# Graph-network layer with an on-chip sort of 212,500 edges: rows that carry their node, parts of 72 and 32 rounds, counts by the Sign function

### Which function is being tuned?

```python
row = src                                   # 212,500 edges, unsorted, 12,500 nodes
seg_sum = segment_sum(edge_attr, row)       # [12500, 32]
seg_max = segment_max(edge_attr, row)
cnt = segment_sum(ones, row)
seg_mean = seg_sum / maximum(cnt, 1.0)
seg_max = where(cnt > 0, seg_max, 0.0)
h = concatenate([seg_sum, seg_max, seg_mean, u[0]], axis=1)
h = relu(h @ W1 + b1) @ W2 + b2
out = layernorm(x + h)                      # [12500, 64]
```

### Which lines change?

The first part has 72 rounds (1,152 columns) and the second 32 (512 columns). A sorted row has a 33rd float, its node number, which ScalarE writes behind the loaded features; GpSimd waits for that too. The masks of the scans come from comparing neighbouring rows' node numbers, in chunks of 128 rows (the second part in pieces of 64, 128, 128, 128, 64); the marks by matmul are gone. Part one is counted in units of 5 quads of columns: VectorE builds all 5 low one-hots and 3 high ones, and ScalarE applies Sign to the other 8 high columns, whose sums are turned to counts by a difference of neighbours. Part two is counted in the last 64 rounds of part one, two quads a round, instead of four. A node that crosses from one partition to the next has its fixed row stored in a block of 128 spare rows by one plain DMA. The gathers have buffers of their own and are not released by ScalarE's copies. 26 trial DMAs of GpSimd at the start are taken out.

```diff
+    PRS = [72, 32]
+    PR = PRS[0]
+    R = [n * J * K for n in PRS]
+    COL0 = [0, R[0]]
+    assert sum(PRS) == ROUNDS
+    W = F + 1
+    ROWS = [P * r for r in R]
...
+    UQ, HQ = 5, 3
+    SQ = UQ - HQ
+    CU = R[0] // (UQ * K)
+    LQ = R[0] // K - CU * UQ
+    assert 0 < LQ <= HQ
+    UF = CU + 1
+    CB = R[1] // (2 * K)
+    CB0 = PR - CB
...
+    CH = 128
+    CP = 3
+    NCA = R[0] // CH
+    SHARE = [5, 5, 5, 5, 6, 6]
...
+    PARTS = [64, 128, 128, 128, 64]
...
-    trials = [128, 128, 128, 127, 127, 125, 125, 126, 124, 120, 120, 112, 112, 96, 64, 64, 32, 20, 16, 16]
-    wide = [128, 128, 64, 64, 16, 16]
...
+            def store_fix(ph):
+                sp.wait_ge(s_fo, ph + 1)
+                sp.dma_start(scan_dram[ph][SPARE[ph]:ZROW[ph], :], fixo[:]).then_inc(s_fs, 16)
...
+                g.wait_ge(s_id, J * i + j + 1)
                 g.wait_ge(s_pos, J * i + j + 1)
                 g.nop(nofuse=True)
                 for k in range(tiles):
                     g.indirect_dma_start(rows_dram[ph], bass.IndirectOffsetOnAxis(pos[0:parts, j, k:k + 1], 0),
                                          feat[0:parts, j, k, :], None).then_inc(s_scat[j], 16)
...
-            def fix_write(ph):
-                g.wait_ge(s_fo, ph + 1)
-                g.indirect_dma_start(scan_dram[ph], bass.IndirectOffsetOnAxis(fixi[:, ph:ph + 1], 0),
-                                     fixo[:], None).then_inc(s_fs, 16)
-            rounds(PR, FIX0)
+            rounds(0, PR, 0)
+            rounds(PR, ROUNDS - 1, 1)
             fix_read(0)
-            rounds(FIX0, FIX0 + 6)
-            fix_write(0)
-            rounds(FIX0 + 6, ROUNDS - 1)
...
-            gather(0, 0, 0, ga, s_ga, s_h0, None)
-            gather(1, 1, 0, ga, s_ga, s_h0, None)
-            with g.Fori(1, GP) as m:
-                gather(2 * m, 0, 0, ga, s_ga, s_h0, 2 * m - 1)
-                gather(2 * m + 1, 1, 0, ga, s_ga, s_h0, 2 * m)
+            g.wait_ge(s_end, 2)
+            for t in range(NT):
+                g.indirect_dma_start(h0[:, t, :], None, scan_dram[0],
...
             fix_read(1)
-            fix_write(1)
...
+                g.indirect_dma_start(g1[:, t, :], None, scan_dram[1],
...
+            quads = keys[:, 1, 0:CU * UQ * K].rearrange("p (u q) -> p u q", u=CU)
+            nc.vector.tensor_scalar(negk[:], quads[:, :, HQ * K:UQ * K], -1.0, 0.5, ALU.mult, ALU.add).then_inc(s_nk, 1)
...
+                hots(cn_lo[:, b, 0:m, :, :], 0, P, c, m)
+                hots(cn_hi[:, b, 0:mh, :, :], 1, NT, c, mh).then_inc(s_oh1, 1)
...
+            nc.vector.tensor_copy(node[:, 0:R[0]], srck[:, 0:R[0]]).then_inc(s_node, 1)
+            with v.Fori(1, CU // 2) as i:
+                for b in range(2):
+                    count_unit(2 * i + b, b, UQ * K * (2 * i + b), UQ, HQ)
+            if CU % 2:
+                count_unit(CU - 1, 0, UQ * K * (CU - 1), UQ, HQ)
+            count_unit(CU, CU % 2, UQ * K * CU, LQ, LQ)
...
+                if ph == 0:
+                    v.wait_ge(s_cnt, UF)
+                    then(nc.vector.tensor_copy(tmpn[:], pS))
+                    then(nc.vector.tensor_tensor(quo[:, 1:NT], tmpn[:, 1:NT], tmpn[:, 0:NT - 1], ALU.subtract))
+                    then(nc.vector.tensor_tensor(quo[:, 0:1], tmpn[:, 0:1], tmpn[:, NT - 1:NT], ALU.add))
+                    then(nc.vector.scalar_tensor_tensor(out=cnt[:, 0, :], in0=quo[:], scalar=0.5, in1=pN,
+                                                        op0=ALU.mult, op1=ALU.add))
...
-            def flag_column(c, n, q, ph, b):
-                v.wait_ge(s_flag, n + 2 * q + 1 + ph * NQ * (NC + 2))
-                nc.vector.tensor_scalar(ohq[:, b, :], iota_b[:], first_q[:, bass.ds(c, 1)], None, ALU.is_equal)
-                nc.vector.tensor_scalar(ohr[:, b, :], iota16[:, 0:RQ], flat_r[:, bass.ds(n, 1)], None,
-                                        ALU.is_equal).then_inc(s_ohr, 1)
...
+            def chunk_opens(b):
+                then(nc.vector.tensor_copy(first[:], xs[:, b, 0, F:W]))
+                then(nc.vector.tensor_copy(lid[:], xs[:, b, 0, F:W]))
+                then(nc.vector.memset(lead[:], 0.0))
+            def chunk_masks(k, b, n):
+                ids = xs[:, b, 0:n, F]
+                nc.vector.tensor_tensor(pM[0][:, 1:n], ids[:, 1:n], ids[:, 0:n - 1], ALU.is_equal).then_inc(s_mask, 1)
+                nc.vector.tensor_tensor(pM[0][:, 0:1], ids[:, 0:1], lid[:], ALU.is_equal).then_inc(s_mask, 1)
+                v.wait_ge(s_mask, MASKS * k + 2)
+                nc.vector.tensor_scalar(pM[1][:, 0:n], pM[0][:, 0:n], 2.0, -1.0, ALU.mult, ALU.add).then_inc(s_mask, 1)
+                nc.vector.scalar_tensor_tensor(
+                    out=same[:, 0:n], in0=ids, scalar=first[:, 0:1], in1=ones[:, 0:n], op0=ALU.is_equal, op1=ALU.mult,
+                    accum_out=lp[:, b:b + 1]).then_inc(s_mask, 1)
+                nc.vector.tensor_copy(lid[:], xs[:, b, n - 1, F:W]).then_inc(s_mask, 1)
+                v.wait_ge(s_mask, MASKS * k + 4)
+                nc.vector.tensor_scalar(pM[1][:, 0:n], pM[1][:, 0:n], FLT_MAX, None, ALU.mult).then_inc(s_mask, 1)
+                nc.vector.tensor_tensor(lead[:], lead[:], lp[:, b:b + 1], ALU.add).then_inc(s_mask, 1)
+                v.wait_ge(s_mask, MASKS * (k + 1))
+            def scans(b, kind, features, n, opens):
                 for f in features:
+                    c = kind * F + f
                     last = nc.vector.tensor_tensor_scan(
-                        sc[:, b, :, kind * F + f], masks[kind], xs[:, b, :, f],
-                        sc[:, 1 - b, CH - 1, kind * F + f:kind * F + f + 1],
+                        sc[:, b, 0:n, c], pM[kind][:, 0:n], xs[:, b, 0:n, f],
+                        sc[:, 1 - b, opens, c:c + 1] if opens is not None else (0.0, -FLT_MAX)[kind],
                         (ALU.mult, ALU.min)[kind], (ALU.add, ALU.max)[kind])
...
+                    if count is not None and j == 1:
+                        n, b = count
+                        count_unit(UF + n, b, COL0[1] + 2 * K * n, 2, 2)
                     if scan is not None:
                         k, b, m, part = scan
-                        if part == 0 and j == 0:
+                        step = part * J + j
+                        kind, at_ = step // len(SHARE), step % len(SHARE)
+                        if step == 0:
                             v.wait_ge(s_xs[b], 16 * (m + 1))
-                        if j == 0 and part in (0, 2):
                             v.wait_ge(s_open, 1)
-                            v.wait_ge(s_half, 2 * k + 1 + part // 2)
-                            chunk_mask(k, part // 2)
-                        n = FP // J
-                        f0 = FP * (part % 2) + n * j
-                        done = scans(b, pM, part // 2, range(f0, f0 + n))
-                        if j == J - 1 and part % 2:
+                            chunk_masks(k, b, CH)
+                        if at_ == 0:
+                            v.wait_ge(s_half, 2 * k + 1 + kind)
+                        f0 = sum(SHARE[:at_])
+                        done = scans(b, kind, range(f0, f0 + SHARE[at_]), CH, CH - 1)
...
+                if c == 0:
+                    chunk_opens(b)
+                chunk_masks(k, b, n)
+                if c == NCB - 1:
+                    v.sem_inc(s_lid, 1)
+                v.wait_ge(s_so[b], 16 * (k // 2))
+                opens = PARTS[c - 1] - 1 if c else None
+                scans(b, 0, range(F), n, opens)
+                if c == NCB - 1:
+                    crosses(1)
+                scans(b, 1, range(F), n, opens).then_inc(s_sc, 1)
...
+                count_quads(b, range(HQ), pN)
+                t.wait_ge(s_sg, u + 1)
+                for q in range(SQ):
                     for k in range(K):
-                        last = mm(pN, cn_lo[:, j, :, k], cn_hi[:, j, :, k], start=False, stop=True,
+                        last = mm(pS, cn_lo[:, b, HQ + q, :, k], sg[:, b, K * q + k, :], start=False, stop=True,
...
-            def flags(n, b):
-                t.wait_ge(s_ohr, n + 1)
-                mm(pQ, ohq[:, b, :], ohr[:, b, :], start=False, stop=True, skip_group_check=True).then_inc(s_flag, 1)
...
+                mm(pX[:, 2, 0:1], shift[:], lid[:], start=True, stop=True).then_inc(s_sh, 1)
...
+            def write_nodes(s, j, i):
+                if not (isinstance(i, int) and i == 0):
+                    a.wait_ge(s_scat[j], 16 * K * i)
+                act(feat[:, j, :, F], node[:, bass.ds(K * s, K)], ACT.Copy).then_inc(s_id, 1)
...
+            def signs(u, b, wait=True):
+                if wait:
+                    a.wait_ge(s_cnt, u - 1)
+                for n in range(SQ * K):
+                    last = act(sg[:, b, n, :], iota_b[:, 0:NT], ACT.Sign, bias=negk[:, bass.ds(u, 1), n])
+                last.then_inc(s_sg, 1)
...
-            def keep_rows(q, b, m):
-                a.wait_ge(s_g[b], 16 * G * (m + 1))
```

(188 more changed lines are left out.)

485 lines of the change are left out of this document (207 added, 278 removed).

### What does the profiler show before the change?

One profiled execution on the slowest core, in us unless ns is written; L12 is line 12 of the kernel. 1 busy time (PEld: TensorE's weight loads), 2 busy tenths in 40 slices (PEclk: granted clock), 3 DMA queues, 4 the chain that ended last, 5 costly groups with the idle time before them and its releaser, 6 DMA issues. The chain is left out here.

```text
span 2662.9 us, 55106 instructions
## 1 busy us (share of the span) xinstructions
PE 1845.1 (69%) x12740; PEld 1385.4 (52%) x12948; DVE 1579.6 (59%) x7547; ACT 1128.9 (42%) x3242; POOL 1917.4 (72%) x1907
## 2 busy tenths in 40 slices
PE   5877777777776778777777677677777778400087
PEld 4665565555555656666555555455555656300055
DVE  9966555555555444444767777778743233299646
ACT  6854444444444444444444444444444444200022
POOL 6167777777777777777777777777777777775175
PEclk9998878778788676676768878888766575555555
DMA  3001001001011010101222222221221111167322
GB/s 72 3 21 25 24 24 25 24 24 25 25 25 26 24 25 24 25 24 26 77 77 82 72 103 78 103 101 54 77 77 25 25 25 25 43 217 275 156 44 49
DMA packets 142474, 151.49 MB, mean 57 GB/s; under 512 B 51561, under 2 KB 134768, under 8 KB 138310
## 3 DMA queue, kind: packets, MB, share of 16 engines
q1 hardware_dynamic: 81926, 116.52, 12.7%
q0 software_dynamic: 60480, 34.35, 5.9%
HBM read 65.12 MB, written 85.58 MB: 57 GB/s over the span
## 5 line engine op out<-in xcount | busy, mean ns | idle before, releaser
L437 POOL DMA_INDIRECT sorted_rows<-feat,pos x1661 | 1673.4, 1007 | 567.3 <-issue 491.7
L962 PE MATMUL banks<-table,loTf 128*128 128x98 f32 x3328 | 897.5, 361 | 0.0
L962 PEld LDWEIGHTS banks<-table,loTf 128*128 128x128 f32 x3328 | 687.8, 256 | 0.2
L957 PE MATMUL banks<-oh_hi,oh_lo 128*128 128x98 bf16 x1664 | 442.5, 266 | 249.9 <-ACT table L1096 248.3
L1083 ACT ACTIVATE loT<-banks 128x512 bf16<-128x512 bf16 x416 | 248.4, 597 | 698.6 <-PE banks L936 696.1
L1096 ACT ACTIVATE table<-banks 128x98 f32<-128x98 f32 x1664 | 424.2, 255 | 156.6 <-PE banks L957 148.6
L619 DVE SCALAR_TENSOR_TENSOR picked<-banks,oh_hi 128x98 f32<-128x98 f32 x1664 | 329.2, 252 | 231.7 <-PE banks L963 225.3
L627 DVE CAST pos<-posf 128x4 int32<-128x4 f32 x416 | 74.9, 180 | 644.9 <-DMA sorted_rows<-feat,pos 638.0
L957 PEld LDWEIGHTS banks<-oh_hi,oh_lo 128*128 128x128 bf16 x1664 | 201.6, 121 | 472.3 <-ACT table L1096 464.9
L963 PE MATMUL banks<-oh_hi,earlier 128*128 128x98 bf16 x1664 | 442.6, 266 | 0.0
L1087 ACT ACTIVATE earlier<-banks 128x512 bf16<-128x512 f32 x416 | 248.4, 597 | 332.1 <-PE banks L946 331.7
(11 more groups left out here) (151 smaller groups left out, 1809.7 us busy)
## 6 DMA issues: line engine op xcount, KB each, us to landing
scanned_rows<-sc SPq DMA_DIRECT2D x16, 3328.0 KB, 10.5
xs<-sorted_rows SPq DMA_DIRECT2D x16, 1664.0 KB, 8.7
sorted_rows<-feat,pos POOLq DMA_INDIRECT x1661
feat<-in_edge_attr SPq DMA_DIRECT2D x415, 64.0 KB
out<-xs SPq DMA_DIRECT2D x13, 224.0 KB, 2.4
gs<-scanned_rows,ga POOLq DMA_INDIRECT x98, 6.5
gs<-scanned_rows,gb POOLq DMA_INDIRECT x98, 2.5
sc<-in_src SPq DMA_DIRECT2D x1, 416.0 KB, 3.2
```

The lines of the kernel that those rows point to most:

```text
L437: g.indirect_dma_start(rows_dram[ph], bass.IndirectOffsetOnAxis(pos[0:parts, j, k:k + 1], 0), feat[0:parts, j, k, :], None).then_inc(s_sca ...
L957: mm(C, oh_lo[:, j, :, k], oh_hi[:, j, :, k], start=False, stop=True, skip_group_check=True).then_inc(s_C, 1)
L962: mm(row, loTf[:, j % 2, k, :], table[:, k % 2, :], start=True, stop=False)
```

### How long did it take before?

| | |
|---|---|
| time, median of 3 runs | 2666.93 us (2664.41 to 2673.97) |
| profiled execution | 2665.0 us, span 2662.9 us |
| busy: TensorE / VectorE / ScalarE / GpSimd | 1845.1 / 1579.6 / 1128.9 / 1917.4 us |
| scatters of rows, line 437, GpSimd | 1,661, busy 1673.4 us, mean 1007 ns; idle before them 567.3 us, of it 491.7 us "issue" in 1,613 of the gaps |
| gathers of part two, line 479, GpSimd | 98, mean 961 ns; idle before them 31.5 us |
| masked scans, line 654, VectorE | 1,024, busy 348.0 us |
| marks, line 969, TensorE | 512 matmuls of 416 columns, 174.4 us |

### What was expected?

GpSimd's row of 1,661 indirect scatters was taken to bound the kernel, so only its start, pace and what follows it could move the end: +28 - 20 - 58 = -50 us, giving 2616 us, range 2580 to 2650.

### Did it help?

Run time went down by 2.9%.

| | before | after |
|---|---|---|
| time, median | 2667.49 us (2664.41 to 2673.97) | 2592.11 us (2588.91 to 2593.55) |
| ratio, 95% interval | | 0.9713 [0.9692, 0.9733] |
| span of the profiled execution | 2662.9 us | 2586.8 us |

A forecast was written before the change was run, and what follows sets the result against it.

The forecast's parts named there:

- +28, -20 and -58 us: Changes forecast for the first scatter's start, the scatters' pace and the stretch behind the last scatter; sum -50 us.
- the last stretch: From the first gather of part two to the end: the last 146 us were claimed to stay.
- The floor under it: Behind the last scatter: 98 gathers of part one, 123 us, put the fix some 128 us behind it.
- The gain was put at 58 us: Behind the last scatter: 512 rows scanned instead of 832, about 113 us against 168, with the gathers also there.
- The forecast's own figures (187 and 128): Microseconds from the last scatter to the start of the fix, before and after the change.
- Start: Counting ahead of the sort: 57 units of about 2.4 us, 137 us against 106; first scatter about 28 us later.
- the 3 us that the forecast took off: Ahead of the first scatter: 3 us less, as the second half of the keys is no longer split in step one.
- Pace: The row of scatters: median 967 ns, mean 1,007, excess 66 us in all; a third of it, 20 us, goes.
- The two reasons that the prediction gave: For quicker scatters, 20 us: marks go from all engines, and counting inside the sort covers 512 columns, not 832.
- The rival that the prediction named: Scatters of 33 words cost GpSimd 0.05 us more each: 1,661 x 0.05 = 83 us, 2700 us; chance of slower 0.07.

### Why was the prediction right, and which of its terms were off?

The forecast was 2616 us, faster, with 2580 to 2650 as range; measured 2592.11, a ratio of 0.9713. Its frame held: GpSimd's 1,661 indirect scatters stand in one row, so only the first scatter's start, their pace, and what stands behind the last can move the end. It had put +28, -20 and -58 us there. The trace shows +16.5, -28.4 and -64.8, and +0.6 in the last stretch. All three terms erred to the same side, by 11.5, 8.4 and 6.8 us. That is 26.7 together; less the 0.6 us of the last stretch it is the distance between the forecast 50 us and the 76.1 of the two traces.

**Main cause: the smaller second part shortens the tail.** Behind the last scatter the rows of part two are scanned, 512 now and 832 before; the time from the last scatter to the first gather of part two fell from 193.8 to 129.0 us, 64.8 of the 76.1 us of the two profiled executions. With the parts set to 56 and 48 rounds in the new kernel (768 rows left) and all else kept, that time was 180.7 us, with a wait of 51.03 us of GpSimd for the scans' store. So it is the number of rows, and not the new masks, the plain store of the fix or the gathers' own buffers: two further pieces of 128 rows cost 51.7 us, 25.8 each. At that price 832 rows would take 193.6 us in the new kernel, the 193.8 of the old one.

**Net, the smaller part is worth about half of that.** What leaves part two is counted ahead of the sort instead. From 56 and 48 rounds to 72 and 32 the first scatter comes 27.4 us later for 256 more columns, so the 320 columns moved here cost the start about 34 us (an estimate at the same price), and 31 of the 64.8 us are left, still the largest gain. The rest of the 76.1 us is a faster counting (the start grew by 16.5 and not by 34 us) and the quicker scatters, 28.4 us. In agreement with this, the new kernel with parts of 56 and 48 rounds took 2607.04 us, already 59 us less than the old one.

**The floor under it was seen rightly.** The prediction said that the 98 gathers of part one, 123 us, would now set when the fix can start, some 128 us behind the last scatter; the read for the fix started 124.4 us behind it (2311.31 to 2435.75). With half the scans of part two left out, it started at 2435.86, and the ratio was 0.9716 against 0.9713 with all of them. So a still smaller second part should gain nothing there, while it would lengthen the counting ahead of the sort; that was not run. The gain was put at 58 us and came to 64.8: half of the difference is these 124.4 us against 128, and 1.6 us are the fix, whose read and store took 4.5 us up to the first gather instead of 6.1. The forecast's own figures (187 and 128) give 59.

**Start, sized 11.5 us too high.** The forecast took VectorE as what sets the pace of the counting and put a unit of 20 columns at 2.4 us; it took 2.13 in the mean, which makes 15 us for 57 units. Adding up the busy times of back-to-back instructions (0.69 and 0.56 us) counts their overlap twice. The distance from one start to the next (0.61 and 0.50 us) gives 2.28 us, and one instruction for five quads is cheaper still. The other way went the 3 us that the forecast took off because the second half of the keys is no longer split in the first step: from the first one-hot of the sort to the first scatter it took 12.0 us in both kernels. VectorE is also not alone: from 60 to 140 us it is busy for 79.36 us and ScalarE, with its Signs, for 80.00, so a faster VectorE alone should have gained next to nothing. With Sign taken out and VectorE building all five high quads, a unit took 2.45 us, the first scatter came at 177.8 us instead of 157.7, and the kernel took 2607.35 us. So that 320 more columns ahead of the sort cost 16.5 us and not 37 is owed to ScalarE, which takes two high quads in five.

**Pace, sized 8.4 us too low; its size was a guess.** The prediction took a third of what the mean scatter has over the median, 20 of 66 us, gave no row for the third, and put it down to the marks and to fewer counted columns, with the row of 132 bytes free. The stage fell by 28.4 us, of which 26.2 are shorter scatters. The traces tell which, when each of the 1,661 scatters is sorted by what VectorE ran beside it in its first 0.89 us (if several, the first of this table's order):

| beside the scatter | before: number, mean ns | us over 967 ns each | after: number, mean ns | us over 967 ns each |
|---|---|---|---|---|
| one-hots of the counting | 158, 1162 | 30.7 | 88, 1189 | 19.5 |
| one-hots of the sort | 387, 1047 | 30.8 | 425, 1018 | 21.7 |
| the marks' comparisons | 112, 1019 | 5.8 | - | - |
| scans | 140, 967 | 0.0 | 186, 967 | -0.1 |
| anything else or nothing | 864, 967 | -0.2 | 962, 967 | -0.1 |

So nearly all of the excess lies beside VectorE's one-hots. Of the 26.2 us, 11.2 went beside those of the counting, 9.1 beside those of the sort and 5.8 beside the marks. The two reasons that the prediction gave are among them and make 17 us; the 9.1 us it did not have. The sort has as many one-hots in both kernels, so there it must be a matter of when they run: with nothing but a wait of ScalarE for the scatters added to the old kernel, that figure fell from 30.8 to 23.9 us and the stage by 6.4, and with rows of 33 words to 25.2 us and the stage by 6.8. Which moment is the good one stays open. An intervention agrees with the table: building the one-hots of the 64 inner units a second time, read by nobody, raised the sum over all scatters by 17 us (13.7 beside the counting, 3.1 beside the sort), and the stage grew by 17.3. The number of counted columns alone does not give the size: with parts of 56 and 48 rounds, 96 units instead of 64, the figure of the counting was 22.3 us, that of the sort 13.3, and the stage was 2151.3 us long against 2153.6. The rival that the prediction named, 0.05 us more per scatter of 33 words, fell: the median is 967 ns in both kernels, and the old kernel with such rows took 2658.15 us against 2665.64.

One of the scatters of the kernel before, between two of ordinary length:

```profile
699.35 0.97 POOL L437 DMA_INDIRECT sorted_rows<-feat,pos  x1 [0.30 <-issue]
...
700.53 0.68 DVE L534 TENSOR_TENSOR cn_lo<-keys,iotak 128x1024 bf16<-128x1024 bf16 x1
700.62 1.43 POOL L437 DMA_INDIRECT sorted_rows<-feat,pos  x1 [0.30 <-issue]
701.13 0.56 DVE L534 TENSOR_TENSOR cn_hi<-keys,iotak 128x784 bf16<-128x784 bf16 x1
...
703.70 0.96 POOL L437 DMA_INDIRECT sorted_rows<-feat,pos  x1 [0.30 <-issue]
```

**How VectorE and GpSimd hold each other up.** The profile of the kernel before shows it once in the open, with VectorE as the one that is held up: a one-hot of 0.56 us took 13.76 us, while GpSimd added two tensors for as long:

```profile
27.44 13.76 DVE L534 TENSOR_TENSOR cn_hi<-keys,iotak 128x784 bf16<-128x784 bf16 x1
```

```profile
27.01 13.77 POOL L421 TENSOR_TENSOR xn<-xn,b2b 128x6272 f32<-128x6272 f32 x1 [19.54 <-DMA xn<-in_x]
```

The two exclude each other. The Trainium skill, page "SBUF — State Buffer", section "Who interferes with whom", states such an exclusive lock between VectorE and GpSimd, for a VectorE instruction with two SBUF inputs against a GpSimd instruction that reads SBUF. These two rows agree. The scatters of the table above fit it in the main: the one-hots, which read two tensors of SBUF, go with long scatters, while the scans, which take their mask from a PSUM bank and one tensor from SBUF, go with 967 ns. The marks' comparisons read one tensor of SBUF and go with 1,019 ns, and why is open. That it is the same lock is not shown: in the rows above the one-hots run beside the long scatter for 1.07 us, and it is 0.47 us longer than its neighbours.

### What carries over to other kernels?

Where one engine issues a long row of equal instructions, cut the span at its first and its last one and price three things: what delays the first, what slows the row, what stands behind the last. Split a two-part pipeline so that what must follow the last part (here the scan, 25.8 us for 128 rows a partition) just fits under other work of that stretch (here 98 gathers, 123 us); beyond that a smaller last part buys nothing. Set against it what the larger first part costs: here 27.4 us of the start for 51.7 us of the tail. Scale a throughput from start to start, not from busy times. And where a row of equal instructions has a mean above its median, sort them by what runs beside them before a share of the excess is forecast: here it lay beside one kind of instruction of one engine.

### What did the runs show of the hardware that had not been expected?

- With VectorE's one-hots following each other without a gap from 28 to 153 us, GpSimd's addition of 13.8 us got through only at their end, 139.7 us after its start, and then held VectorE for 12.64 us. In the kernels before and after it got in at once, and VectorE lost the 13.8 us in the middle of its counting. Either way about the same is lost, ahead of the first scatter. Why it got in at once in some kernels and not in this one stays open.
- Work of VectorE beside GpSimd's indirect scatters is not all alike: beside the one-hots of the counting the mean scatter of the kernel before took 1,162 ns, beside its scans 967 ns, as good as with nothing beside it (966 ns).
- A wait of ScalarE, added to the kernel before with no work in it, made it faster: 2657.61 us against 2665.64, ratio 0.9969 [0.9956, 0.9981]. The mean scatter from 2000 to 2270 us fell from 998 to 973 ns, that of all rounds only from 1,007 to 1,004. Rows of 33 words instead of 32 had the same effect on the time: 2658.15 us, ratio 0.9969 [0.9959, 0.9980].
